# The last row of a fused attention and gated feed-forward kernel: a Newton step on another engine, an early clear, a split matmul and a moved subtraction

## The chip, the cores and the metric

The kernel runs on one core of a Trainium2 chip. A core has five engines that run their own instruction queues in order and meet at semaphores: TensorE (PE, matmuls), VectorE (DVE), ScalarE (ACT), GpSimd (POOL) and SyncE (SP, which here only issues DMAs). The metric is the device time of one execution in microseconds. Before the change it is 937.39 us, the median of three runs that lie between 937.16 and 938.22 us.

## The reference

Four sequences of 1024 tokens with 128 channels pass two layers, each a residual sum around a normalised branch:

```python
x = x + _layernorm(_L0_attn_ref(_layernorm(x), weight))
x = x + _layernorm(_L0_ffn_ref(_layernorm(x), W_r, W_k, W_v, mu_r, mu_k))
```

The first branch is attention with 16 heads of 8 channels without separate queries and keys; each head's output is 128 wide and is projected by its own 128x128 slice of `weight`. The second branch mixes each token with the one before it and gates:

```python
xr = mu_r * x + (1.0 - mu_r) * x_prev
xk = mu_k * x + (1.0 - mu_k) * x_prev
r = sigmoid(xr @ W_r.T)
k_act = square(relu(xk @ W_k.T))
out = r * (k_act @ W_v.T)
```

## The kernel before

The 4096 tokens are cut into eight rows of 512 (`RB` = 4 blocks of 128 tokens). A row takes 16 steps, one per head, so there are 128 steps (`LAST_STEP` = 127). In a step TensorE makes scores, ScalarE takes their exponential, VectorE and GpSimd's DMAs split it in a high and a low half (`e_hi`, `e_lo`), TensorE multiplies by the tokens (`ps_o`), and the result is split again (`o_hi`, `o_neg`, L1302 for the last step), projected (`ps_r`, or `ps_s` in the last step, L672 to L674), divided by its denominator (`rden`, `part`) and added to `acc`. One extra column of the projection, number 127 (`C - 1`), carries that denominator. It is "marked" and has to be zero before `acc` goes into the normalisation.

The order of work on every engine is written out by hand: one Python loop over quads (half steps) calls small functions, and each queue holds its instructions in that order. The second layer of a row is spread over the loop during the next row's steps (`row_part`). Its normalisations take mean and variance with bn_stats and bn_aggr, then an inverse root: GpSimd makes a first guess with a power (`near_inverse`, L392 and L394), VectorE improves it with one Newton step (`row_newton`, L1151 to L1163), and ScalarE or VectorE apply it. `fnw` holds these roots. Index 2 is the normalisation of the branch's output.

The eighth row has no row after it, so its second layer runs alone at the end of the program, from functions that begin with `last_`. It is handled in two halves of 256 tokens (`HALVES`, `PAIR` blocks each). On VectorE they stand in this order: two splits of the last step (`last_split`), reciprocals of the denominators (`last_invert`), the add of step 126 (L1143), and for each half the add of step 127 (L1315), a memset of the marked column (L1318), and statistics (L1329, L1334); then the means are subtracted (L1340), the root is refined (`last_root`), and `last_grow` makes the residual sum x1 (`yn`). A second normalisation gives `z`. TensorE turns `z` (L680), ScalarE copies it to `zT`, a token per column, with the column before it at the left edge. ScalarE then makes `(1 - mu) * prev` twice (L932 for the key, L933 for the gate, both into `sq`) and VectorE adds `mu * now` (`last_mix`, L1374). Key and gate matmuls (L693, L687), ScalarE's Relu, Square and Tanh (L944, L946, L938), the value matmul (L701) and the gated product (L1381) follow; the output is normalised (L1329 to L1351) with its mean subtracted on VectorE (L1340), and `last_grow` (L1356) makes the rows that SyncE stores.

Three more things stand in that tail. VectorE's Newton step for the seventh row's output normalisation comes ahead of the last splits. ScalarE applies that root (L787) between two square roots. And TensorE runs 38 matmuls that no one reads (`keep_warm`, L708) while it waits. ScalarE loads a table of functions three times (ACT_TABLE_LOAD at L952, L957 and L963): for Sqrt, Tanh and Sqrt again.

Of the kernel before, what the change touches and what calls it, by code (L numbers as in the profile page):

```python
# [5 lines left out]
F32 = mybir.dt.float32  # L6
# [6 lines left out]
P = 128  # L13
# [20 lines left out]
def sandwich(nc, x, weight, w_r, w_k, w_v, mu_r, mu_k, out):  # L34
# [22 lines left out]
    with ctx:  # L57
# [6 lines left out]
        def sem(name):  # L64
# [81 lines left out]
        mu_rest = sb("mu_rest", [P, 2], F32)  # L146
        l_x1 = yn[:, 0:RB, :]
        l_rest = flat(sq[:]).rearrange("p (i t) -> p i t", i=2)
# [47 lines left out]
        l_grown, l_z, l_turned, l_zT, l_rest_k, l_rest_r, l_mix_r, l_mix_k, rest_ok = (  # L196
            sem(f"l_{s}") for s in ("grown", "z", "turned", "zT", "rest_k", "rest_r", "mix_r", "mix_k", "rest_ok"))
# [171 lines left out]
        def _(pool):  # L369
# [75 lines left out]
            for k in range(LAST):  # L445
                if ROUNDED <= k < QUADS:
                    cast(k)
                for r, o in rows_at(k):
                    row_part(o, r)
                b, o = next_batch(k)  # L450
                if b is not None:
                    if o == 25:
                        root_batch(b)
                    if o in (PER_ROW + 3, PER_ROW + 4):
                        low_batch(b, o - PER_ROW - 3)
                    if o == PER_ROW + 20:
                        mark_batch(b)
            pool.wait_ge(mix_k, LAST_ROW)
            nc.gpsimd.tensor_copy(zT[:, 0:1], zT[:, BANK:BANK + 1]).then_inc(prev_ok, 1)
            pool.wait_ge(f_in, 80)  # L460
            nc.gpsimd.tensor_scalar(mu_rest[:], mu[:], -1.0, 1.0, ALU.mult, ALU.add).then_inc(rest_ok, 1)

        @block.tensor
        def _(pe):
# [251 lines left out]
            last_key(0)  # L716
            last_gate(0)
            last_key(1)
            last_gate(1)
            last_kv(0)  # L720
            last_kv(1)

        @block.scalar
        def _(act):
# [198 lines left out]
            def last_zT(u):  # L923
                now = zT[:, 1 + WIDE * u:1 + WIDE * (u + 1)]
                prev = zT[:, WIDE * u:WIDE * (u + 1)]
# [34 lines left out]
            for u in range(HALVES):  # L960
                last_relu(u)
                last_sigmoid(u)
            nc.scalar.activation(idle[:], consts[:, 0:1], ACT.Sqrt)  # L963
            last_sqrt(2, slice(0, RB), HALVES)

        @block.vector
        def _(dve):
# [211 lines left out]
            def row_part(o, r):  # L1179
# [9 lines left out]
                if o in (6, 16, 35):  # L1189
                    row_newton((6, 16, 35).index(o), r)  # L1190
# [105 lines left out]
            last_acc = acc[:, LAST_ROW % 2]  # L1296
            ALL = slice(0, RB)
# [13 lines left out]
            def last_add(u):  # L1311
                a = last_acc
                dve.wait_ge(l_scaled, u + 1)
                dve.wait_ge(added, LAST_STEP)
                dve.tensor_tensor(a[:, pair(u), :], a[:, pair(u), :], part[:, LAST_STEP % 2, pair(u), :],  # L1315
                                  ALU.add).then_inc(l_added, 1)
                dve.wait_ge(l_added, u + 1)
                dve.memset(a[:, pair(u), C - 1:C], 0.0).then_inc(l_full, 1)  # L1318
                dve.wait_ge(l_full, u + 1)
                last_sums(0, pair(u), a)  # L1320
# [16 lines left out]
            def last_centre(n, i, here, src, count):  # L1337
                size = here.stop - here.start
                dve.wait_ge(l_mean[i], count)
                dve.tensor_tensor(l_mid[:, n, here, :], src[:, here, :],  # L1340
                                  l_mv[:, i, here, 0:1].to_broadcast([P, size, C]), ALU.subtract).then_inc(l_mid_ok[n], 1)
# [25 lines left out]
            def last_mix(u):  # L1367
                now = zT[:, 1 + WIDE * u:1 + WIDE * (u + 1)]
                dve.wait_ge(l_zT, u + 1)
                dve.wait_ge(gate_ps, LAST_ROW)  # L1370
                dve.wait_ge(key_ps, LAST_ROW)
                for i, rest, ready in ((1, l_rest_k, l_mix_k), (0, l_rest_r, l_mix_r)):
                    dve.wait_ge(rest, u + 1)
                    dve.scalar_tensor_tensor(out=mix[:, i, wide(u)], in0=now, scalar=mu[:, i:i + 1],  # L1374
                                             in1=l_rest[:, i, wide(u)], op0=ALU.mult, op1=ALU.add).then_inc(ready, 1)
# [18 lines left out]
            last_centre(0, 0, ALL, last_acc, HALVES)  # L1394
# [12 lines left out]
            for u in range(HALVES):  # L1407
                last_gated(u)
                last_centre(1, 2, pair(u), gated, u + 1)
# [25 lines left out]
```

## Time and profile before

| | |
|---|---|
| median of three runs | 937.39 us (937.16 to 938.22) |
| the profiled execution's own time | 938.51 us |
| its span in the trace | 936.7 us |
| busy: TensorE, VectorE, ScalarE, GpSimd | 909.5, 864.2, 755.9, 213.2 us |
| L1121 on VectorE in the steps, mean of 256 | 2280 ns |
| share of the span: the same | 97%, 92%, 81%, 23% |
| chain that ended last, by engine | PE 90%, SyncE's queue 4%, DVE 2% |

The busy table says which engine is the bound over the whole span: TensorE is busy in 97% of it, and the chain of waits lies on it for 90%. In the steps, that is until about 911 us, nothing but TensorE's own work sets the pace. The last 25 us are another thing: there the engines take turns, and a chain of short dependent instructions runs from one to the next. For that stretch shares say little, and the timeline is the view to read: each line has a start, a duration, the engine and line of the kernel, what is written from what, the shape, how many instructions are merged in the line, and in brackets how long the engine sat idle before and what released it.

### The profile page before, as it was taken

How to read it: one execution, taken by the hardware profiler on the slowest of the kernel's cores; microseconds unless marked ns; L12 is line 12 of the kernel's file. 1: busy time of each engine (PE TensorE's matmuls, PEld its weight loads, DVE VectorE, ACT ScalarE, POOL GpSimd, SP SyncE). 2: the span in 40 equal slices, each digit the busy share in tenths (PEclk: the TensorE clock that was granted, in tenths of full speed). 3: DMA queues.
4: the chain of work that ended last, by engine and by line, in shares of the span. 5: the costliest groups of instructions: out<-in, count | busy, mean ns of one | idle time of the engine just before them, and what ended most of it. 6: DMA issues, size and time to landing. Idle time of an engine off the chain costs nothing.

```text
span 936.7 us, 17734 instructions
## 1 busy us (share of the span) xinstructions
PE 909.5 (97%) x6057; PEld 440.1 (47%) x6057; DVE 864.2 (92%) x1207; ACT 755.9 (81%) x1052; POOL 213.2 (23%) x344
## 2 busy tenths in 40 slices
PE   4999999999999999999999999999999999999995
PEld 2344444445444445444444454444554444544453
DVE  7999898999899999999889999999989998999977
ACT  7878788788788878888778878888878887788855
POOL 2111241221131412312122323222113131131210
PEclk9999999999999999999999999999999999999998
DMA  7999989999899988999899898899989998999830
GB/s 216 200 223 185 210 176 217 217 196 204 180 185 201 186 178 175 210 191 222 177 183 189 181 200 170 176 223 212 192 179 180 201 184 167 186 183 200 168 68 24
DMA packets 100618, 173.65 MB, mean 185 GB/s; under 512 B 21040, under 2 KB 63408, under 8 KB 100528
## 3 DMA queue, kind: packets, MB, share of 16 engines
q0 software_dynamic: 36576, 133.19, 73.9%
q1 hardware_dynamic: 63952, 39.32, 15.4%
q8 instruction: 49, 0.80, 0.3%
q14 instruction: 41, 0.34, 0.1%
HBM read 28.77 MB, written 10.49 MB: 42 GB/s over the span
## 4 chain that ended last, share of the span: by engine, by line
PE 90%; SPq 4%; DVE 2%; DMA 1%; ACT 1%; issue 1%; POOLq 0%; DVEq 0%; POOL 0%; ACTq 0%
PE ps_o L577 25%; PE ps_o L579 22%; PE ps_o L578 22%; PE ps_s L558 8%; PE ps_r L593 3%; PE ps_r L595 3%; PE ps_r L594 3%; SPq L321 2%; SPq L328 2%; PE ps_x L610 1%; PE ps_x L620 1%; PE ps_x L616 1%; DMA op_t<-scr_t 1%; ACT e_f L744 0%; DMA scr_s<-yT 0%
## 5 line engine op out<-in xcount | busy, mean ns | idle before, releaser
L1121 DVE TENSOR_TENSOR e_lo<-e_f,e_hi 128x2048 f16<-128x2048 f32 x256 | 583.7, 2280 | 33.1 <-DMA e_hi<-e_f 32.3
L744 ACT ACTIVATE e_f<-ps_s 128x2048 f32<-128x2048 f32 x256 | 481.3, 1880 | 145.6 <-PE ps_s L558 136.9
L577 PE MATMUL ps_o<-e_hi,y_hi 128*128 128x512 f16 x1024 | 391.2, 382 | 0.1
L578 PE MATMUL ps_o<-e_lo,y_hi 128*128 128x512 f16 x1024 | 388.6, 379 | 0.0
L579 PE MATMUL ps_o<-e_hi,y_lo 128*128 128x512 f16 x1024 | 388.5, 379 | 0.0
L415 POOL DMA_DIRECT2D e_hi<-e_f x254 | 137.7, 542 | 672.9 <-ACT e_f L744 601.6
L577 PEld LDWEIGHTS ps_o<-e_hi,y_hi 128*128 128x128 f16 x1024 | 99.7, 97 | 149.0 <-issue 48.0
L579 PEld LDWEIGHTS ps_o<-e_hi,y_lo 128*128 128x128 f16 x1024 | 100.3, 98 | 121.3 <-issue 0.6
L756 ACT ACTIVATE part<-ps_r,rden 128x128 f32<-128x128 f32 x500 | 142.4, 374 | 14.3 <-DVE rden L1133 14.0
L578 PEld LDWEIGHTS ps_o<-e_lo,y_hi 128*128 128x128 f16 x1024 | 100.4, 98 | 91.4 <-issue 0.9
L558 PE MATMUL ps_s<-op_t,op_s 32*128 32x512 f16 x1024 | 102.5, 388 | 4.8 <-ACT e_f L744 2.8
L1143 DVE TENSOR_TENSOR acc<-acc,part 128x512 f32<-128x512 f32 x119 | 83.5, 702 | 11.1 <-ACT part L756 10.1
L593 PE MATMUL ps_r<-w_hi,o_hi 128*128 128x128 f16 x500 | 90.2, 219 | 0.4 <-ACT part L756 0.4
L1127 DVE SCALAR_TENSOR_TENSOR o_neg<-o_hi,ps_o 128x512 f16<-128x512 f16 x127 | 85.9, 676 | 4.9 <-ACT o_hi L749 4.8
L595 PE MATMUL ps_r<-w_neg,o_neg 128*128 128x128 f16 x500 | 90.2, 219 | 0.0
L594 PE MATMUL ps_r<-w_lo,o_hi 128*128 128x128 f16 x500 | 90.2, 219 | 0.0
L749 ACT ACTIVATE o_hi<-ps_o 128x512 f16<-128x512 f32 x127 | 75.6, 596 | 1.3 <-PE ps_o L579 1.3
L558 PEld LDWEIGHTS ps_s<-op_t,op_s 32*128 32x128 f16 x1024 | 26.4, 91 | 67.4 <-issue 49.2
L593 PEld LDWEIGHTS ps_r<-w_hi,o_hi 128*128 128x128 f16 x500 | 48.9, 98 | 15.4 <-issue 0.9
L594 PEld LDWEIGHTS ps_r<-w_lo,o_hi 128*128 128x128 f16 x500 | 48.9, 98 | 14.5
L595 PEld LDWEIGHTS ps_r<-w_neg,o_neg 128*128 128x128 f16 x500 | 48.9, 98 | 0.0
L1133 DVE RECIPROCAL rden<-ps_r 128x4 f32<-128x4 f32 x125 | 21.8, 175 | 4.3 <-PE ps_r L595 4.3
(236 smaller groups left out, 421.1 us busy)
## 6 DMA issues: line engine op xcount, KB each, us to landing
e_hi<-e_f POOLq DMA_DIRECT2D x254, 512.0 KB, 4.9
op_t<-scr_t SPq DMA_DIRECT2D x496, 32.0 KB, 3.7
op_s<-scr_s SPq DMA_DIRECT2D x496, 16.0 KB, 3.4
scr_s<-yT SPq DMA_DIRECT2D x12, 256.0 KB, 4.3
scr_t<-yT SPq DMA_DIRECT2D x12, 256.0 KB, 5.1
out_dram<-res SPq DMA_DIRECT2D x7, 256.0 KB, 4.7
xs<-in_L_attn_x_dram SPq DMA_DIRECT2D x3, 512.0 KB, 6.8
w_last<-in_L_attn_weight_dram SPq DMA_DIRECT2D x1, 1024.0 KB, 11.6
```

Source lines behind the costliest of these rows:

```text
L415: nc.gpsimd.dma_start(flat(e_hi[:, ring]), flat(e_f[:, k % EF_RING])).then_inc(cast_in[ring], 16)
L558: mm = nc.tensor.matmul(ps_s[:, g, :], op_s[here, slot, q * P:(q + 1) * P], op_t[here, slot, :], start=True, stop=True)
L577: nc.tensor.matmul(dst, y_hi[:, b % 2, s, :], e_hi[:, ring, g, :], start=(q == 0 and g == 0), stop=False)
L578: nc.tensor.matmul(dst, y_hi[:, b % 2, s, :], e_lo[:, ring, g, :], start=False, stop=False)
L579: mm = nc.tensor.matmul(dst, y_lo[:, b % 2, s, :], e_hi[:, ring, g, :], start=False, stop=(q == 1 and g == 3))
L593: nc.tensor.matmul(dst, o_hi[:, j % O_RING, here], w_hi[:, j % H, :], start=True, stop=False)
L594: nc.tensor.matmul(dst, o_hi[:, j % O_RING, here], w_lo[:, j % H, :], start=False, stop=False)
L595: mm = nc.tensor.matmul(dst, o_neg[:, j % O_RING, here], w_neg[:, j % H, :], start=False, stop=True)
L744: nc.scalar.activation(e_f[:, k % EF_RING], ps_s[:], ACT.Exp, scale=1.0 / ROOT).then_inc(weighed, 1)
L756: ins = nc.scalar.activation(part[:, j % 2, i, :], projected_ps(j)[:, i * P:(i + 1) * P], ACT.Identity, scale=rden[:, j % 2, i:i + 1])
L1121: dve.tensor_tensor(flat(e_lo[:, ring]), flat(e_f[:, k % EF_RING]), flat(e_hi[:, ring]), ALU.subtract).then_inc(split, 1)
L1127: dve.scalar_tensor_tensor(out=o_neg[:, j % O_RING, :], in0=o_hi[:, j % O_RING, :], scalar=2.0 ** O_BITS, in1=ps_o[:, j % 2, :], op0=ALU.m ...
```

## The change

Five edits, all of which touch the end of the program only:

- The Newton step of the seventh row's output normalisation (six small operations) is done by GpSimd, behind its power, and is taken out of VectorE's queue.
- The marked column of `acc` is cleared once, by a memset ahead of the last splits; the adds of steps 126 and 127 then leave that column out (127 of 128 columns). The two memsets between add and statistics go. The add of step 126 moves behind the second reciprocal.
- The key is `W_k` applied to `mu * now + (1 - mu) * prev`. GpSimd scales the weights' rows beforehand by mu and by 1 - mu (`l_key_w`, in `sq`), and TensorE accumulates two matmuls, on `now` and on `prev`, which are two views of `zT`. The mixed operand of the key and ScalarE's two products go. The gate's operand is made on VectorE as `(now - prev) * mu + prev`.
- TensorE does both keys, then gate and value of the first half, then of the second. ScalarE does Relu and Square of both halves and then both Tanh.
- The last subtraction of means is done by ScalarE: VectorE negates the means (`l_neg`), ScalarE adds them as a bias to `gated` after the last table load, half 0 ahead of the last square root, half 1 behind it.

```diff
@@ gpsimd, behind the loop
+            def last_newton():
+                v, y, a, bias = (fnw[:, 2, n, :] for n in range(4))
+                pool.wait_ge(f_near[2], 2 * LAST_ROW)
+                step(nc.gpsimd.tensor_tensor(a, y, y, ALU.mult))
...
+                nc.gpsimd.tensor_scalar(bias, bias, -1.0, None, ALU.mult).then_inc(f_root[2], 1)
+            def last_key_weights():
...
+                for n, share in ((0, mu), (1, mu_rest)):
+                    nc.gpsimd.tensor_scalar(l_key_w[:, n, :], wT[:, 1, :], share[:, 1:2], None,
+                                            ALU.mult).then_inc(l_key_w_ok, 1)
+            last_newton()
+            last_key_weights()
             pool.wait_ge(mix_k, LAST_ROW)
             nc.gpsimd.tensor_copy(zT[:, 0:1], zT[:, BANK:BANK + 1]).then_inc(prev_ok, 1)
@@ tensor
             def last_key(u):
-                pe.wait_ge(l_mix_k, u + 1)
-                nc.tensor.matmul(half_ps("key", u), wT[:, 1, :], mix[:, 1, wide(u)], start=True,
-                                 stop=True).then_inc(l_key_ps, 1)
...
+                pe.wait_ge(l_zT, u + 1)
+                pe.wait_ge(l_key_w_ok, 2)
+                pe.wait_ge(prev_ok, ROWS)
+                nc.tensor.matmul(half_ps("key", u), l_key_w[:, 0, :], now, start=True, stop=False)
+                nc.tensor.matmul(half_ps("key", u), l_key_w[:, 1, :], prev, start=False, stop=True).then_inc(l_key_ps, 1)
@@ scalar
-                act.wait_ge(l_zT, u + 1)
-                act.wait_ge(rest_ok, 1)
-                nc.scalar.activation(l_rest[:, 1, wide(u)], prev, ACT.Copy, scale=mu_rest[:, 1:2]).then_inc(l_rest_k, 1)
-                nc.scalar.activation(l_rest[:, 0, wide(u)], prev, ACT.Copy, scale=mu_rest[:, 0:1]).then_inc(l_rest_r, 1)
+            def last_centre(u):
+                act.wait_ge(l_minus, u + 1)
+                act.wait_ge(l_gated, u + 1)
+                for k in range(PAIR * u, PAIR * (u + 1)):
+                    ins = nc.scalar.activation(l_mid[:, 1, k, :], gated[:, k, :], ACT.Identity, bias=l_neg[:, k:k + 1])
+                ins.then_inc(l_mid_ok[1], 1)
...
             nc.scalar.activation(idle[:], consts[:, 0:1], ACT.Sqrt)
+            last_centre(0)
             last_sqrt(2, slice(0, RB), HALVES)
+            last_centre(1)
@@ vector
-                if o in (6, 16, 35):
+                if o in (6, 16) or o == 35 and r < LAST_ROW - 1:
                     row_newton((6, 16, 35).index(o), r)
...
+            def last_clear():
+                dve.wait_ge(added, LAST_STEP - 1)
+                dve.memset(last_acc[:, :, C - 1:C], 0.0).then_inc(l_full, 1)
+            def add_near():
+                dve.wait_ge(scaled, LAST_STEP)
+                dve.wait_ge(added, LAST_STEP - 1)
+                dve.tensor_tensor(last_acc[:, :, MOST], last_acc[:, :, MOST], near_part[:, :, MOST], ALU.add).then_inc(added, 1)
...
+            def last_minus(u):
+                dve.wait_ge(l_mean[2], u + 1)
+                dve.tensor_scalar(l_neg[:, pair(u)], l_mv[:, 2, pair(u), 0], -1.0, None, ALU.mult).then_inc(l_minus, 1)
...
             def last_grow(n, i, here, dst, add_, count):
-                dve.wait_ge(l_mid_ok[n], count)
                 for k in blocks_of(here):
+                    dve.wait_ge(l_mid_ok[n], min(k // PAIR + 1, count))
...
+            last_clear()
             for u in range(HALVES):
                 last_split(u)
             last_invert(0)
-            add(LAST_STEP - 1)
             last_invert(1)
+            add_near()
```

VectorE's queue from the last reciprocal of step 126 to the statistics of the first half, in the kernel before; `fnw` is the Newton step of the seventh row, `o_neg` the last splits, L1318 the memset of the marked column:

```order
L1133 RECIPROCAL rden<-ps_r 128x4
L1151 SCALAR_TENSOR_TENSOR fnw<-fnw 128x4
L1152 TENSOR_TENSOR fnw<-fnw 128x4
L1153 SCALAR_TENSOR_TENSOR fnw<-fnw 128x4
L1163 SCALAR_TENSOR_TENSOR fnw<-fmv,fnw 128x4
L1302 SCALAR_TENSOR_TENSOR o_neg<-o_hi,ps_o 128x256 x2
L1309 RECIPROCAL rden<-ps_s 128x2
L1143 TENSOR_TENSOR acc<-acc,part 128x512
L1309 RECIPROCAL rden<-ps_s 128x2
L1315 TENSOR_TENSOR acc<-acc,part 128x256
L1318 MEMSET acc 128x2
L1329 BN_STATS l_st<-acc 128x6 x2
```

The same stretch of VectorE's queue in the changed kernel (its line numbers are higher):

```order
L1163 RECIPROCAL rden<-ps_r 128x4
L1333 MEMSET acc 128x4
L1345 SCALAR_TENSOR_TENSOR o_neg<-o_hi,ps_o 128x256 x2
L1352 RECIPROCAL rden<-ps_s 128x2 x2
L1338 TENSOR_TENSOR acc<-acc,part 128x4x127
L1358 TENSOR_TENSOR acc<-acc,part 128x2x127
L1370 BN_STATS l_st<-acc 128x6 x2
```

The four `fnw` instructions are gone, the memset stands ahead of the splits, and the add of step 126 stands behind both reciprocals.

TensorE's queue from the transpose of `z` to the end, before (`mix` in L693 is the key's operand, in L687 the gate's; `kr` is the activated key):

```order
L680 MATMUL ps_s<-ident,z 128x128 x4
L693 MATMUL ps_r<-mix,wT 128x256
L687 MATMUL ps_s<-wT,mix 128x128 x2
L693 MATMUL ps_s<-mix,wT 128x256
L687 MATMUL ps_o<-wT,mix 128x128 x2
L701 MATMUL ps_x<-wT,kr 128x128 x2
L701 MATMUL ps_o<-wT,kr 128x128 x2
```

And in the changed kernel, where `sq` holds the two scaled weights:

```order
L702 MATMUL ps_s<-ident,z 128x128 x4
L719 MATMUL ps_r<-zT,sq 128x256
L720 MATMUL ps_r<-zT,sq 128x256
L719 MATMUL ps_s<-zT,sq 128x256
L720 MATMUL ps_s<-zT,sq 128x256
L709 MATMUL ps_s<-wT,mix 128x128 x2
L727 MATMUL ps_x<-wT,kr 128x128 x2
L709 MATMUL ps_o<-wT,mix 128x128 x2
L727 MATMUL ps_o<-wT,kr 128x128 x2
```

Two key matmuls became four, they read `zT` and not `mix`, and the first half's value matmul stands ahead of the second half's gate.

## Rows read from the trace of the kernel before

**Rows 1.** Timeline, VectorE, the last row's head; columns as told above.
```profile
912.02 0.18 DVE L1133 RECIPROCAL rden<-ps_r 128x4 f32<-128x4 f32 x1 [0.79 <-PE ps_r L595]
912.66 0.16 DVE L1151 SCALAR_TENSOR_TENSOR fnw<-fnw 128x4 f32<-128x4 f32 x1 [0.46 <-POOL fnw L394]
...
913.33 0.75 DVE L1302 SCALAR_TENSOR_TENSOR o_neg<-o_hi,ps_o 128x256 f16<-128x256 f16 x2
...
914.44 0.68 DVE L1143 TENSOR_TENSOR acc<-acc,part 128x512 f32<-128x512 f32 x1
...
915.23 0.42 DVE L1315 TENSOR_TENSOR acc<-acc,part 128x256 f32<-128x256 f32 x1
915.72 0.06 DVE L1318 MEMSET acc<- 128x2 f32 x1
915.82 0.49 DVE L1329 BATCH_NORM_STATS2 l_st<-acc 128x6 f32<-128x128 f32 x2
...
917.86 0.69 DVE L1340 TENSOR_TENSOR w_raw<-acc,l_mv 128x512 f32<-128x512 f32 x1
```

**Rows 2.** Timeline, GpSimd, the power ahead of the seventh row's Newton step.
```profile
911.59 1.03 POOL L394 TENSOR_TENSOR fnw<-fnw,consts 128x4 f32<-128x4 f32 x1
```

**Rows 3.** Timeline, ScalarE, from the copy of the turned z to the second Sqrt table.
```profile
924.59 0.39 ACT L929 ACTIVATE zT<-ps_s 128x256 f32<-128x256 f32 x1 [0.88 <-PE ps_s L680]
...
927.03 0.36 ACT L944 ACTIVATE kr<-ps_r 128x256 f32<-128x256 f32 x1
927.42 0.42 ACT L946 ACTIVATE kr<-kr 128x256 f32<-128x256 f32 x1
...
928.87 0.37 ACT L938 ACTIVATE gate<-ps_o 128x256 f32<-128x256 f32 x1
929.25 1.28 ACT L963 ACT_TABLE_LOAD   x1
930.54 0.20 ACT L963 ACTIVATE idle<-consts 128x1 f32<-128x1 f32 x1
```

**Rows 4.** Timeline, TensorE, from the matmuls that nobody reads to the first values.
```profile
914.49 8.37 PE L708 MATMUL ps_x<-y_hi,ident 128*128 128x512 f16 x38
924.11 0.95 PE L680 MATMUL ps_s<-ident,z 128*128 128x128 f32 x4 [1.26 <-DVE z L1363]
926.19 0.70 PE L693 MATMUL ps_r<-mix,wT 128*128 128x256 f32 x2 [1.13 <-DVE mix L1374]
...
927.93 0.61 PE L687 MATMUL ps_o<-wT,mix 128*128 128x128 f32 x4
928.37 0.61 PE L701 MATMUL ps_x<-wT,kr 128*128 128x128 f32 x4
```

**Rows 5.** Timeline, VectorE, the output of the last row.
```profile
929.02 0.42 DVE L1381 SCALAR_TENSOR_TENSOR gated<-gate,ps_x 128x256 f32<-128x256 f32 x1 [0.69 <-PE ps_x L701]
...
930.28 0.42 DVE L1340 TENSOR_TENSOR w_raw<-gated,l_mv 128x256 f32<-128x256 f32 x1
...
932.47 0.18 DVE L1348 RECIPROCAL l_w<-l_w 128x4 f32<-128x4 f32 x1
```

**Rows 6.** Timeline, ScalarE, the last scaling, and the seventh row's output normalisation.
```profile
914.56 1.30 ACT L911 ACTIVATE part<-ps_s,rden 128x128 f32<-128x128 f32 x4 [1.18 <-DVE rden L1309]
...
918.07 1.63 ACT L787 ACTIVATE res<-gated,fnw 128x128 f32<-128x128 f32 x4
```

**Rows 7.** Timeline, GpSimd and VectorE side by side, at two places in the steps.
```profile
578.64 1.60 POOL L403 TENSOR_TENSOR y_lo<-yn,y_hi 128x512 f16<-128x512 f32 x1
579.15 1.64 DVE L1143 TENSOR_TENSOR acc<-acc,part 128x512 f32<-128x512 f32 x1
...
756.56 1.03 POOL L394 TENSOR_TENSOR fnw<-fnw,consts 128x4 f32<-128x4 f32 x1
757.03 2.26 DVE L1121 TENSOR_TENSOR e_lo<-e_f,e_hi 128x2048 f16<-128x2048 f32 x1
```

**Rows 8.** Windows: stretch, length, busy time (count) of PE, PEld, DVE, ACT, POOL; PEclk.
```profile
911.90:913.80 1.90, 0.08 (x2) 0.00 (x0) 1.22 (x7) 1.19 (x5) 1.03 (x3) 1.00 0.00 0
```

More of the change, by code:

```diff
@@ L195, in sandwich @@
         l_mid_ok = [sem(f"l_mid_ok_{i}") for i in range(2)]
-        l_grown, l_z, l_turned, l_zT, l_rest_k, l_rest_r, l_mix_r, l_mix_k, rest_ok = (
-            sem(f"l_{s}") for s in ("grown", "z", "turned", "zT", "rest_k", "rest_r", "mix_r", "mix_k", "rest_ok"))
+        l_grown, l_z, l_turned, l_zT, l_mix_d, l_mix_r, rest_ok, l_key_w_ok, l_minus = (
+            sem(f"l_{s}") for s in ("grown", "z", "turned", "zT", "mix_d", "mix_r", "rest_ok", "key_w_ok", "minus"))
         l_gate_ps, l_gate, l_key_ps, l_relu, l_key, l_kv_ps, l_gated, l_out = (
@@ L715, in _ @@
                 last_turn(u)
[L716 to L721, printed above, removed]
+            for u in range(HALVES):
+                last_key(u)
+            for u in range(HALVES):
+                last_gate(u)
+                last_kv(u)
         @block.scalar
@@ L961, in _ @@
                 last_relu(u)
+            for u in range(HALVES):
                 last_sigmoid(u)
             nc.scalar.activation(idle[:], consts[:, 0:1], ACT.Sqrt)
+            last_centre(0)
             last_sqrt(2, slice(0, RB), HALVES)
+            last_centre(1)
         @block.vector
@@ L1296, in _ @@
             last_acc = acc[:, LAST_ROW % 2]
+            last_part = part[:, LAST_STEP % 2]
+            near_part = part[:, (LAST_STEP - 1) % 2]
+            MOST = slice(0, C - 1)
+            def last_clear():
[5 more added lines that the diff above has]
+                dve.tensor_tensor(last_acc[:, :, MOST], last_acc[:, :, MOST], near_part[:, :, MOST], ALU.add).then_inc(added, 1)
             ALL = slice(0, RB)
@@ L1311, in last_add @@
             def last_add(u):
-                a = last_acc
+                here = last_acc[:, pair(u), MOST]
                 dve.wait_ge(l_scaled, u + 1)
                 dve.wait_ge(added, LAST_STEP)
-                dve.tensor_tensor(a[:, pair(u), :], a[:, pair(u), :], part[:, LAST_STEP % 2, pair(u), :],
-                                  ALU.add).then_inc(l_added, 1)
+                dve.tensor_tensor(here, here, last_part[:, pair(u), MOST], ALU.add).then_inc(l_added, 1)
                 dve.wait_ge(l_added, u + 1)
-                dve.memset(a[:, pair(u), C - 1:C], 0.0).then_inc(l_full, 1)
-                dve.wait_ge(l_full, u + 1)
-                last_sums(0, pair(u), a)
+                dve.wait_ge(l_full, 1)
+                last_sums(0, pair(u), last_acc)
                 last_moments(0, pair(u))
@@ L1335, in last_moments, with last_centre @@
                 ins.then_inc(l_mean[i], 1)
[L1337 to L1341, printed above, removed]
+            def last_centre():
+                dve.wait_ge(l_mean[0], HALVES)
+                dve.tensor_tensor(l_mid[:, 0], last_acc, l_mv[:, 0, :, 0:1].to_broadcast([P, RB, C]),
+                                  ALU.subtract).then_inc(l_mid_ok[0], 1)
+            def last_minus(u):
+                dve.wait_ge(l_mean[2], u + 1)
+                dve.tensor_scalar(l_neg[:, pair(u)], l_mv[:, 2, pair(u), 0], -1.0, None, ALU.mult).then_inc(l_minus, 1)
             def last_root(i, here, count):
@@ L1368, in last_mix @@
                 now = zT[:, 1 + WIDE * u:1 + WIDE * (u + 1)]
+                prev = zT[:, WIDE * u:WIDE * (u + 1)]
                 dve.wait_ge(l_zT, u + 1)
+                dve.wait_ge(prev_ok, ROWS)
                 dve.wait_ge(gate_ps, LAST_ROW)
[L1371 to L1375, printed above, removed]
+                dve.wait_ge(mix_k, LAST_ROW)
+                dve.tensor_tensor(mix[:, 2, wide(u)], now, prev, ALU.subtract).then_inc(l_mix_d, 1)
+                dve.wait_ge(l_mix_d, u + 1)
+                dve.scalar_tensor_tensor(out=mix[:, 0, wide(u)], in0=mix[:, 2, wide(u)], scalar=mu[:, 0:1], in1=prev,
+                                         op0=ALU.mult, op1=ALU.add).then_inc(l_mix_r, 1)
             def last_gated(u):
@@ L1408, in _ @@
                 last_gated(u)
-                last_centre(1, 2, pair(u), gated, u + 1)
+                last_minus(u)
             last_root(2, ALL, HALVES)
```

19 lines of the change are left out of this document (14 added, 5 removed).

## The prediction

> **What bounds the kernel now.** Read the page's busy table first: TensorE is busy for 97% of the span, so whatever is saved beside it in the steps is worth nothing. The change touches nothing before about 912 us. From there on only the timeline helps, engine by engine, because work passes from one engine to the next and the one that is late changes every microsecond. The reader should look in each row for its start, its duration and the bracket with what ended the idle time.
>
> Three stretches of that tail matter. First, VectorE's reciprocal of step 126 starts at 912.02, but its last splits start at 913.33, because GpSimd's power ends at 911.59 + 1.03 = 912.62 and four Newton instructions stand between [rows 1, 2]. TensorE has no work for that time. Second, the turned z lands in `zT` at 924.59 + 0.39 = 924.98 [rows 3], and the first key matmul starts at 926.19, after 1.13 of idle time that ended with VectorE's mix [rows 4]. Third, from the first gated product at 929.02 to the reciprocal of the last root at 932.47 VectorE works without a pause [rows 5]; ScalarE's last table load, 929.25 to 930.53, is hidden beside it [rows 3]. What comes after 932.47, the rest of the root, the last sum and the store, is not changed and moves with it.
>
> **The change, part one: up to the subtraction of means at 917.86.** All times are those of the profiled execution.
>
> *Newton step and clear.* Without the four `fnw` instructions VectorE goes on from the reciprocal at 912.02. Small instructions there follow each other by about 0.1 (the memset at 915.72 and the next at 915.82 [rows 1]), so the memset stands at 912.12 and the splits at 912.2: 1.13 earlier. GpSimd now needs six operations and two scalings of weights. The only GpSimd duration in the rows of the tail is the power's 1.03 [rows 2]; if each of these nine (with the 1 - mu) took that long, Newton would end by 918.8 and the weights by 921.9. ScalarE wants the root for L787 at 918.07 [rows 6], whose four take 1.63, and its next work comes only after 921; TensorE wants the weights at about 924. So even at that bound no one on the path waits.
>
> *The add of step 126.* ScalarE's last scaling starts 914.56 - 913.33 = 1.23 after the splits, so at 913.43; it had been idle since 914.56 - 1.18 = 913.38, so it is free just in time [rows 6]. Its first pair of four lands after half of 1.30, near 914.08. But the add of step 126, which lay in VectorE's idle time, now comes behind both reciprocals. The second one can start when the last projection is through, about 0.2 after L708's place, which is 914.49 - 913.33 = 1.16 behind the splits [rows 4]; that is 913.56. The add starts near 913.65 and with its 0.68 ends at 914.33; the add of step 127 follows at 914.38, not at 914.08. Before, it stood at 915.23 [rows 1]. So 0.85 is left of 1.13, and what is late next is VectorE's own add. Leaving a column out of 128 I cost at nothing: 508 of 512 elements by the same instruction.
>
> *The memsets between add and statistics.* From the add's end, 915.65, to the statistics at 915.82 there is 0.17 with a memset of 0.06 [rows 1]. Without it one wait of about 0.07 stays, so 0.10 is saved, twice, since the second half repeats the pattern: 0.20. The first part gives 0.85 + 0.20 = 1.05. ScalarE's first table load and square root keep their cover.
>
> *A cost that no row of the tail shows.* GpSimd's small operations now run beside VectorE's adds. At 578.64 GpSimd began an operation over 128x512; the add that VectorE began at 579.15 took 1.64, where its like takes 0.68 [rows 1, 7]. That is 0.96 of waiting. At 756.56, however, GpSimd's power over 128x4 ran for 1.03, and the subtraction that VectorE began at 757.03 took 2.26, no more than this line's mean in the steps of 2.28 [rows 7]. So the cost of one meeting lies between 0 and 0.96. The Newton operations have the power's shape, near the lower end; the two scalings have a quarter of the wide operation's columns, 0.24 each at most if waiting goes with columns. Three VectorE adds lie in that time. I take 0.10, an estimate from these rows, and keep 0 and 0.7 (three meetings of 0.24) as ends. First part: 0.95.
>
> The Trainium skill, "SBUF — State Buffer", section "SBUF: two separate sides", states that VectorE and GpSimd share a pair of ports under an exclusive lock, held for the whole instruction, when VectorE reads two SBUF inputs. The add at 579.15 agrees; the subtraction at 757.03, with two SBUF inputs beside a power that was not done, does not. By the rule the first part would be the first rival's below; by the row it stays 0.95.
>
> **Part two: from `zT` to the last root.** I work in the times of before and shift at the end.
>
> *Key.* The first key matmul waits for `zT` alone: 924.98 + 0.05 = 925.03, not 926.19. One matmul over 256 columns comes as two records, 0.70 long [rows 4]. Four records over 128 columns hold TensorE for 928.37 - 927.93 = 0.44, so two over 256 hold it 0.44 too; the first after idle time I take at 0.54. Two accumulated matmuls for half 0: 0.98, to 926.01; for half 1: 0.88, to 926.89, its result some 0.16 later at 927.05. The second copy to `zT` is 0.4 behind the first and so in time. If each matmul held TensorE for its whole 0.70, the second key would come at 927.83: 0.78 worse, which is the far end.
>
> *ScalarE.* Relu 0 runs at 926.21, its Square at 926.60. Relu 1 starts at 927.09, Square 1 0.39 later at 927.48 (the distance of 927.03 and 927.42), Tanh 0 0.32 after that at 927.80, to 928.17 [rows 3]. TensorE meanwhile: gate 0 from 926.89, value 0 from 927.33, gate 1 from 927.77 with its result 0.61 later at 928.38 [rows 4]. Tanh 1: 928.42. The table load starts 929.25 - 928.87 = 0.38 after it, at 928.80; the dummy Sqrt 1.29 later at 930.09; ScalarE is free at 930.29.
>
> *VectorE.* The gate's operand takes two instructions of about 0.42 (the size of L1381 [rows 5]) after `zT`, done by 926, and gate 0 is wanted at 926.89: covered by the keys. The first gated product comes behind Tanh 0, at 928.21, not at 929.02. The means are known 930.28 - 929.02 = 1.26 later, at 929.47. Instead of a subtraction of 0.42 a negation of two columns stands there, about 0.09 of VectorE's time; the second half begins at 929.56, its mean is negated at 930.82, and the root's first instruction goes at 930.91 with its reciprocal possible at 931.17.
>
> *The moved subtraction.* ScalarE has to do two Identity operations ahead of the last square root. Four of them, with scale and bias, took 1.63 [rows 6]: 0.39 apart. So 930.29 + 0.78 = 931.07 for the square root, 0.30 for its run, and the reciprocal goes at 931.41, not at 932.47. ScalarE, not VectorE, is late here, by 0.24. Half 1's subtraction runs beside the root: done near 932.2, wanted at about 932.7. The gain of part two is 932.47 - 931.41 = 1.06. If the Identities overlapped entirely, 931.17 would hold: 1.30. If they ran end to end at 0.48, the gain would be 0.88.
>
> **Sum.** 0.95 + 1.06 = 2.0. The profiled execution, 938.51, would become 936.5; it lies 1.1 above the median of the runs, so the median goes from 937.39 to 935.4. The bounds: 1.05 + 1.30 = 2.35 at best, 935.0; with 0.7 of waiting for GpSimd and end-to-end Identities, 0.35 + 0.88 = 1.2, 936.2; with the key's far end too, 0.45, 936.9, which needs all three ends at once and is left outside.
>
> **The rivals.**
> *Waiting for GpSimd decides.* VectorE's adds meet GpSimd's chain again and again. For it: the add of 1.64. Against: the subtraction beside the power. Price: three times 0.24, so 0.35 + 1.06 = 1.4, 936.0. It would show as adds well over 0.68.
> *The Newton step was never what the splits waited for.* The split needs ScalarE's copy of `ps_o` and the projection of step 126 as well. The reciprocal at 912.02 shows that the latter had just come [rows 1]; were something else late until 912.7, 0.5 of the 1.13 would go, of which the add of step 126 hides nothing. Price: 2.0 - 0.5 = 1.5, 935.9.
> *The clock falls: slower.* The unread matmuls now begin 1.13 earlier, and end at 922.86 - 1.13 = 921.73, while z is only 0.95 earlier: the gap before the transpose grows from 1.26 to about 1.44. If the granted clock then drops to its lower level, 1.2 GHz, the turn (half of 0.95 on the path), the keys (1.86) and gate 0 (0.44) take twice as long: 2.75 lost, 0.8 more than is gained: 938.2. It decides from the moment at which the clock falls inside that gap. Against it: at 911.98 to 913.81 TensorE was idle for 1.83 and the granted clock stayed at 1.00 in that stretch [rows 8]; and the idle 1.13 ahead of the keys goes.
>
> **How the numbers follow.** A difference of 0.2%, 1.87 us, is about what a measurement of this kernel can tell from none; the forecast of 2.0 lies just beyond it. The forecast's case I give 0.68, with its own range 935.0 to 935.9; waiting for GpSimd 0.16; something else ahead of the split 0.10; the clock 0.06. Below 935.52 lies some 0.8 of the first case and nothing of the others: 0.54 faster. The clock gives slower 0.05. The rest, 0.41, is no change that can be told. The range is 934.7 to 936.4: it takes in both bounds of the sum and the first two rivals.
>
> **What would show it.** Splits near 912.2 and an add of step 127 near 914.4, behind an add of step 126 that starts at 913.6; statistics right behind the adds; the first key matmul directly behind the first copy to `zT`, with no idle second key; the last table load about 1.4 before its old place; the reciprocal of the last root waiting for ScalarE's square root. A step is wrong where these are missing: adds longer than 0.7 speak for the ports, a granted clock under 1.00 between 921 and 928 for the clock, a split still at 913 for something else ahead of it. The prediction is wrong outright if the root's reciprocal stands less than 1.2 before its old place.

## The result and the profile after

The changed kernel takes 935.09 us (median of seven runs, 933.94 to 935.93), the kernel before 937.61 us (seven runs, the three of the table among them, 936.86 to 938.22). The ratio is 0.997 with a 95% interval of 0.9958 to 0.9982: 0.3% faster, 2.5 us. Forecast were 935.4 us and a gain of 2.0. In later rounds the changed kernel took 935.02 us in eight runs, against 937.85 in eighteen of the kernel before, a ratio of 0.9969 (0.9958 to 0.9979).

Executions of one kernel differ by 2 us and more, and most of that arises in the steps, long before the change. The trace of the changed kernel has its last reciprocal of step 126 at 911.19 where that of before has it at 912.02 [rows 1], though nothing ahead of it was touched. To compare tails, all that follows counts from this reciprocal to the end of the span and calls it the tail: 936.7 - 912.02 = 24.68 us before, 933.2 - 911.19 = 22.01 after. The tail is 2.67 us shorter. (A span is given to 0.1, so a tail is good to about 0.05; the times inside it are given to 0.01.)

VectorE at the head of the last row, after (timeline; same columns as in the rows of before):

```profile
911.19 0.18 DVE L1163 RECIPROCAL rden<-ps_r 128x4 f32<-128x4 f32 x1 [0.79 <-PE ps_r L617]
911.30 0.41 DVE L1345 SCALAR_TENSOR_TENSOR o_neg<-o_hi,ps_o 128x256 f16<-128x256 f16 x1
911.32 0.06 DVE L1333 MEMSET acc<- 128x4 f32 x1
...
912.74 0.68 DVE L1338 TENSOR_TENSOR acc<-acc,part 128x508 f32<-128x508 f32 x1
913.52 0.42 DVE L1358 TENSOR_TENSOR acc<-acc,part 128x254 f32<-128x254 f32 x1
913.98 0.49 DVE L1370 BATCH_NORM_STATS2 l_st<-acc 128x6 f32<-128x128 f32 x2
...
915.89 0.69 DVE L1380 TENSOR_TENSOR w_raw<-acc,l_mv 128x512 f32<-128x512 f32 x1
...
920.33 0.18 DVE L1392 RECIPROCAL l_w<-l_w 128x4 f32<-128x4 f32 x1 [0.17 <-ACT l_w L945]
```

Against [rows 1]: the splits stand 0.11 behind the reciprocal and not 1.31; the add of step 127 at 2.33 and not 3.21; the statistics 0.46 behind the add and not 0.59; the subtraction of means at 4.70 and not 5.84, which is 1.14 earlier. The last row here is of interest further down: the second root's reciprocal, at 9.14.

GpSimd meanwhile, after:

```profile
911.87 0.20 POOL L463 TENSOR_TENSOR fnw<-fnw 128x4 f32<-128x4 f32 x1
...
912.73 0.75 POOL L466 TENSOR_TENSOR fnw<-fnw 128x4 f32<-128x4 f32 x1
913.55 0.45 POOL L467 TENSOR_TENSOR fnw<-fmv,fnw 128x4 f32<-128x4 f32 x1
...
914.58 0.87 POOL L477 TENSOR_SCALAR sq<-wT,mu 128x128 f32<-128x128 f32 x1
```

The same small operation takes 0.20 or 0.75; the long one ends at 913.48, just after VectorE's add of 0.68 that began at 912.74. Here GpSimd waits, and VectorE's adds keep their 0.68 and 0.42. It is not so in every execution. In a second trace of the changed kernel the same GpSimd operation takes its 0.20, from 913.36, and VectorE's add takes 0.04 longer:

```profile
913.37 0.72 DVE L1338 TENSOR_TENSOR acc<-acc,part 128x508 f32<-128x508 f32 x1
```

The add of step 127 then stands at 2.38 and not 2.33.

TensorE from the turned z on, after:

```profile
921.79 0.95 PE L702 MATMUL ps_s<-ident,z 128*128 128x128 f32 x4 [0.97 <-DVE z L1407]
922.70 0.70 PE L719 MATMUL ps_r<-zT,sq 128*128 128x256 f32 x2
923.24 0.59 PE L720 MATMUL ps_r<-zT,sq 128*128 128x256 f32 x2
...
924.53 0.61 PE L709 MATMUL ps_s<-wT,mix 128*128 128x128 f32 x4
924.98 0.61 PE L727 MATMUL ps_x<-wT,kr 128*128 128x128 f32 x4
```

ScalarE from the copy of the turned z on, after:

```profile
922.26 0.90 ACT L953 ACTIVATE zT<-ps_s 128x256 f32<-128x256 f32 x2 [0.52 <-PE ps_s L702]
923.87 0.38 ACT L971 ACTIVATE kr<-ps_r 128x256 f32<-128x256 f32 x1 [0.71 <-PE ps_r L720]
...
926.07 0.38 ACT L965 ACTIVATE gate<-ps_o 128x256 f32<-128x256 f32 x1 [0.23 <-PE ps_o L709]
926.48 1.28 ACT L991 ACT_TABLE_LOAD   x1
927.77 0.20 ACT L991 ACTIVATE idle<-consts 128x1 f32<-128x1 f32 x1
927.88 0.68 ACT L959 ACTIVATE w_raw<-gated,l_neg 128x128 f32<-128x128 f32 x2
928.57 0.30 ACT L945 ACTIVATE l_w<-l_mv,consts 128x4 f32<-128x4 f32 x1
```

TensorE's idle 1.13 ahead of the first key [rows 4] is gone: the key starts 0.44 after the start of the copy to `zT`, before it was 1.60. And VectorE at the end, after:

```profile
925.94 0.42 DVE L1427 SCALAR_TENSOR_TENSOR gated<-gate,ps_x 128x256 f32<-128x256 f32 x1 [0.85 <-PE ps_x L727]
...
927.20 0.17 DVE L1385 TENSOR_SCALAR l_neg<-l_mv 128x2 f32<-128x2 f32 x1
...
928.97 0.18 DVE L1392 RECIPROCAL l_w<-l_w 128x4 f32<-128x4 f32 x1
```

From the first gated product to the last root's reciprocal it takes 3.03, against 3.45 in [rows 5]. From the start of the copy to `zT` to that reciprocal it is 928.97 - 922.26 = 6.71, against 932.47 - 924.59 = 7.88: 1.17 for part two. Of these, 0.75 lie ahead of the first gated product (3.68 from the copy's start, 4.43 before) and 0.42 behind it. Behind the reciprocal both tails last 4.23.

So 1.14 + 1.17 = 2.31 of the 2.67 lie in the two parts. The other 0.36 lies between them, from the first root to z, where the change edits nothing.

### The profile page after: what moved, and what is told of

It is laid out like the page before. It is cut to its first block, busy times and chain, and to the rows that moved or that the text cites. A ratio compares the mean times of both kernels' runs of the same rounds, so it can differ in the third digit from the quotient of the medians.

```text
span 933.2 us, 17750 instructions
## 1 busy us (share of the span) xinstructions
PE 908.4 (97%) x6061; PEld 440.6 (47%) x6061; DVE 863.8 (93%) x1202; ACT 755.8 (81%) x1052; POOL 213.1 (23%) x352
## 4 chain that ended last, share of the span: by engine, by line
PE 87%; DVE 4%; SPq 3%; issue 3%; DMA 2%; ACT 1%; DVEq 0%; POOL 0%; ACTq 0%; POOLq 0%
PE ps_o L599 24%; PE ps_o L601 21%; PE ps_o L600 21%; PE ps_s L580 8%; PE ps_r L615 3%; PE ps_r L617 3%; PE ps_r L616 3%; SPq L322 1%; SPq L329 1%; DVE e_lo L1151 1%; DMA e_hi<-e_f 1%; PE ps_x L632 1%; PE ps_x L642 1%; PE ps_x L638 1%; ACT e_f L769 1%
## 5 line engine op out<-in xcount | busy, mean ns | idle before, releaser
L395 POOL TENSOR_TENSOR fnw<-fnw,consts 128x4 f32<-128x4 f32 x21 | 25.1, 1198 | 1.6
```

## The experiments

The tail is the measure, since it does not move with the steps: the kernel before, traced again, had 24.67, the changed kernel again 22.08, of whose 0.07 the longer add makes 0.05. Runs given without a median below are one execution each, so their tails are compared and not their times.

| kernel | tail, us | splits | add of step 127 | second root | first gated product | last root |
|---|---|---|---|---|---|---|
| before | 24.68 | 1.31 | 3.21 | 10.63 | 17.00 | 20.45 |
| before, again | 24.67 | 1.31 | 3.21 | 10.64 | 17.00 | 20.46 |
| changed | 22.01 | 0.11 | 2.33 | 9.14 | 14.75 | 17.78 |
| changed, again | 22.08 | 0.11 | 2.38 | 9.19 | 14.79 | 17.82 |
| Newton on VectorE | 23.33 | 1.40 | 3.63 | 10.44 | 16.05 | 19.08 |
| key as before | 24.16 | 0.11 | 2.33 | 9.15 | 16.85 | 19.89 |
| means on VectorE | 22.50 | 0.11 | 2.37 | 9.19 | 14.79 | 18.24 |
| before, queue shifted | 25.44 | 1.31 | 3.20 | 10.27 | 17.80 | 21.25 |
| before, gaps filled | 24.65 | 1.31 | 3.20 | 10.63 | 16.99 | 20.44 |
| add in the middle | 21.85 | 0.12 | 2.19 | 9.00 | 14.61 | 17.64 |
| more work for GpSimd | 25.05 | 0.11 | 2.33 | 10.92 | 17.74 | 20.77 |
| no unread matmuls | 23.58 | 0.11 | 2.33 | 9.14 | 16.35 | 19.38 |
| other order | 21.86 | 0.11 | 2.38 | 9.19 | 14.60 | 17.63 |
| other order, add in the middle | 21.63 | 0.11 | 2.18 | 8.99 | 14.41 | 17.44 |

All times count from the reciprocal of step 126; "root" is the root's reciprocal on VectorE.

### The Newton step back on VectorE

```diff
-                if o in (6, 16) or o == 35 and r < LAST_ROW - 1:
+                if o in (6, 16, 35):
                     row_newton((6, 16, 35).index(o), r)
...
-            last_newton()
             last_key_weights()
```

> The changed kernel with the seventh row's Newton step back on VectorE, in its old place. If the Newton step was all that held the splits, they start 1.3 us after the reciprocal of step 126 and not 0.1, and the tail grows from 22.0 to about 23.2 us. If something else holds the splits too (ScalarE's copy of the product, the projection of step 126), less than 1.0 comes back.

The splits start at 1.40 and the tail is 23.33, 1.32 longer. With it they stand where they stood before, without it 0.11 behind the reciprocal: it was what held them, and the rival that named something else ahead of them falls. It is worth a little more here than in the kernel before, since the add of step 126 stays behind the second reciprocal and follows the shift in full.

### The key as before

```diff
+                    nc.scalar.activation(l_rest[:, 1, wide(u)], prev, ACT.Copy, scale=mu_rest[:, 1:2])
+                    nc.scalar.activation(l_rest[:, 0, wide(u)], prev, ACT.Copy, scale=mu_rest[:, 0:1])
...
-                nc.tensor.matmul(half_ps("key", u), l_key_w[:, 0, :], now, start=True, stop=False)
-                nc.tensor.matmul(half_ps("key", u), l_key_w[:, 1, :], prev, start=False, stop=True)
+                nc.tensor.matmul(half_ps("key", u), wT[:, 1, :], mix[:, 1, wide(u)], start=True, stop=True)
```

> The changed kernel with the key as before: ScalarE's two products, the mixed operand on VectorE, one matmul for each half, and the old order of keys, gates and Tanh. By the rows of before the first gated product then comes 4.4 us after the copy to zT starts, in the changed kernel 3.7: the tail grows by 0.75 to 22.8 us. If the moved subtraction on ScalarE is the bound behind it, less than 0.4 comes back.

The tail grew by 2.15, far over either expectation. In this execution the granted clock fell as well. Windows of the key's kernel (stretch, length, busy time of PE, PEld, DVE, ACT, POOL with counts, then the granted clock as a share of full speed):

```profile
922.50:923.20 0.70, 0.00 (x0) 0.00 (x0) 0.50 (x2) 0.70 (x3) 0.00 (x0) 1.00 0.00 0
923.50:926.50 3.00, 3.00 (x12) 2.66 (x12) 1.56 (x4) 2.40 (x7) 0.00 (x0) 0.51 0.04 13
```

and its TensorE timeline:

```profile
921.15 0.95 PE L698 MATMUL ps_s<-ident,z 128*128 128x128 f32 x4 [0.99 <-DVE z L1404]
923.24 0.94 PE L711 MATMUL ps_r<-mix,wT 128*128 128x256 f32 x2 [1.14 <-DVE mix L1415]
...
924.83 1.06 PE L711 MATMUL ps_s<-mix,wT 128*128 128x256 f32 x2
```

The second half's key matmul, 0.70 long in the kernel before, takes 1.06 there; 0.51 is the lower level, 1.2 GHz. So the size of the key's part can't be read from this total. What the trace does give ahead of the fall: the first key starts 923.24 - 921.63 = 1.61 after the copy to `zT`, as in the kernel before (1.60), and 1.16 later than in the changed kernel.

### The means back on VectorE

```diff
-            last_centre(0)
             last_sqrt(2, slice(0, RB), HALVES)
-            last_centre(1)
...
-                dve.tensor_scalar(l_neg[:, pair(u)], l_mv[:, 2, pair(u), 0], -1.0, None, ALU.mult)
+                dve.tensor_tensor(l_mid[:, 1, pair(u), :], gated[:, pair(u), :],
+                                  l_mv[:, 2, pair(u), 0:1].to_broadcast([P, PAIR, C]), ALU.subtract)
```

> The changed kernel with the last subtraction of means back on VectorE. If VectorE's work between the first gated product and the last root sets the end, it takes 3.45 us again and not 3.0, and the tail grows by 0.4 to 22.4 us. If ScalarE's table load and square root set the end, the tail stays within 0.1 of 22.0.

The tail is 22.50, and from the first gated product to the last root it is 3.45 again, 0.42 more than in the changed kernel: VectorE's own work sets that stretch. ScalarE, forecast to be late by 0.24, is nearly in time: in the changed kernel its square root starts at 928.57, with the means known at 928.54, and 0.07 is lost against VectorE's own earliest time.

### The 0.36 between the parts

```diff
+            for _ in range(8):
+                step(dve.memset(l_w[:, 0, 0, :], 0.0))
             batch_sums(0, range(HALF))
```

The kernel before, unchanged:

> The kernel before, once more, for its trace. In its first trace the reciprocal of the second root starts 0.45 us after ScalarE's square root ended (0.40 of it without any releaser), in the changed kernel's trace 0.10. Theory A, it belongs to the program: the 0.45 shows again, and the tail (from the reciprocal of step 126 to the end) is 24.7 us. Theory B, it was an accident of one execution: about 0.1 there and a tail of 24.3.

And with eight small memsets at the head of VectorE's queue:

> The kernel before with eight memsets of four columns at the head of VectorE's queue, while it waits for the first input: every later instruction of VectorE stands eight places further on. Theory A1, the 0.35 us without a releaser ahead of the second root's reciprocal hang on a place in VectorE's queue of instructions: they move to another instruction or vanish. Theory A2, they hang on what happens there (ScalarE's square root with a table load right behind it): they stay at that reciprocal, 0.45 behind the square root.

The kernel before, again (timeline, ScalarE's square root and VectorE's reciprocal):

```profile
919.92 0.30 ACT L920 ACTIVATE l_w<-l_mv,consts 128x4 f32<-128x4 f32 x1 [2.21 <-DVE l_mv L1334]
...
920.67 0.18 DVE L1348 RECIPROCAL l_w<-l_w 128x4 f32<-128x4 f32 x1 [0.52 <-ACT l_w L920]
```

With the queue shifted:

```profile
921.34 0.30 ACT L920 ACTIVATE l_w<-l_mv,consts 128x4 f32<-128x4 f32 x1 [2.20 <-DVE l_mv L1336]
...
921.73 0.18 DVE L1350 RECIPROCAL l_w<-l_w 128x4 f32<-128x4 f32 x1 [0.17 <-ACT l_w L920]
```

The wait of 0.45 between the square root's end and its reader belongs to the program: it shows a second time to the hundredth, and a third time in the kernel before with its gaps filled (below; 0.46). Eight instructions ahead of everything take it away, to 0.09, with the same square root and the same table load behind it. So it hangs on a place in VectorE's queue of instructions. The change altered the instructions that stand on VectorE ahead of this place, and so lost the pause without meaning to. The list of DMA transfers shows what happens there. In the three traces with the pause, one packet of a queue of the kind "instruction" (41 packets with 0.34 MB in the whole span, so 8.3 KB each) runs 0.70 behind the start of the late reciprocal, in the first trace of the kernel before at 923.35 (DMA view of 923 to 924: queue, kind, packets, MB, share of 16 engines):

```profile
q14 instruction: 1, 0.01, 3.3%
```

With eight instructions more on VectorE this packet runs 1.68 ahead of that reciprocal, while the queue's other packet in the tail keeps its place, 6.9 behind the reciprocal of step 126. So it goes with VectorE's instructions. In the two traces of the changed kernel it runs 1.4 and 1.1 behind the second root's reciprocal, and there is no pause. That ties the pause to the fetch of VectorE's instructions; how the fetch makes the reciprocal late isn't shown. The Trainium skill, "Runtime: NRT & Kernel Launch", section "Instruction fetch mechanics", states that an engine's instructions are fetched by its own DMA queue in blocks of 256, and that crossing a block is mostly hidden. The trace agrees that instructions come by transfers of their own; here one goes with 0.36 us that were not hidden.

This shifted kernel's tail is nevertheless 0.77 longer than before's, and its clock fell as well: 0.50 from 925.20 to 928.00, a key at 1.22 in place of 0.70.

### The add of step 126 in the middle

```diff
             last_invert(0)
+            add_near()
             last_invert(1)
-            add_near()
```

> The changed kernel with the add of step 126 between the two reciprocals of the last step, as before. If that add is what holds the add of step 127 (0.4 us between ScalarE's first pair and it), the add of step 127 comes 0.2 us earlier and the tail is 21.8 us. If the second pair's scaling, which then comes later, is the bound, the tail stays at 22.0.

The add of step 127 comes at 2.19 and not 2.33, the tail is 21.85. The add of step 126, moved behind the second reciprocal by the change, was what held it, by 0.14 to 0.16; the second pair's scaling, now later, finds cover.

### More work for GpSimd

```diff
             last_newton()
+            pool.wait_ge(f_in, 80)
+            pool.wait_ge(f_ready, 2)
+            for _ in range(4):
+                step(nc.gpsimd.tensor_tensor(flat(wf[:]), flat(wT[:]), flat(wT[:]), ALU.mult))
             last_key_weights()
```

> The changed kernel with four more GpSimd multiplications over 128x384 (their product goes nowhere) between the Newton step and the scaling of the weights, beside VectorE's adds and the subtraction of means. If an operation of GpSimd holds VectorE's adds up, as at 579 us of the kernel before, adds and subtraction there last up to 1 us longer and the tail grows by 0.5 to 2 us. If only GpSimd waits, VectorE's durations stay within 0.1 and the tail at 22.0; the weights are still in time, for the first key is at 11.5 us of the tail.

Timeline, GpSimd's four multiplications and VectorE beside them:

```profile
915.25 3.92 POOL L484 TENSOR_TENSOR wf<-wT 128x384 f32<-128x384 f32 x4
...
915.63 0.73 DVE L1362 TENSOR_TENSOR acc<-acc,part 128x254 f32<-128x254 f32 x1
...
917.19 1.30 DVE L1384 TENSOR_TENSOR w_raw<-acc,l_mv 128x512 f32<-128x512 f32 x1
918.41 0.79 DVE L1394 TENSOR_SCALAR l_w<-l_mv,ws 128x4 f32<-128x4 f32 x1
```

The add of 0.39 takes 0.73, the subtraction of 0.69 takes 1.30, the small operation of 0.22 takes 0.79. The first root is 1.52 later than in the changed kernel. So wide operations of GpSimd do hold VectorE up; the change's own are small and cost 0 or 0.05 in its two traces. The Trainium skill, "SBUF — State Buffer", section "SBUF: two separate sides", states that the two engines share ports under an exclusive lock; the trace agrees for the two-input add and subtraction. The rest of the 3.04 is 0.26 more up to the second root, where GpSimd's scalings of the weights then ran beside VectorE, and after that the clock: TensorE's gap ahead of the transpose was 2.77, and the clock 0.56 from 924 to 926 and 0.58 from 926 to 928.

### Without the unread matmuls

```diff
-WARM = 38
+WARM = 0
```

> The changed kernel without the 38 matmuls that nobody reads. TensorE then stands idle for about 9 us ahead of the transpose of z. If the clock is what a gap there costs, its granted clock falls, the transposes, keys, gates and values run at the lower level, and the tail grows by 1.5 to 3 us, about the 2.75 of the forecast's rival. If the clock stays, the tail is 22.0.

Windows of this kernel:

```profile
919.00:922.00 3.00, 0.29 (x2) 0.29 (x2) 2.62 (x15) 1.78 (x3) 0.00 (x0) 0.50 0.01 3
922.00:925.00 3.00, 2.98 (x9) 2.09 (x8) 2.18 (x6) 0.81 (x3) 0.00 (x0) 0.50 0.00 0
925.00:927.00 2.00, 2.00 (x14) 1.80 (x14) 0.23 (x1) 1.56 (x5) 0.00 (x0) 0.88 0.41 116
```

The clock is at its lower level until after 925 and then rises, so the price is 1.57, not the 2.75 of the rival, which took keys and gate at the lower level throughout.

### The gaps filled, and the changed kernel again

```diff
-WARM = 38
+WARM = 42
...
                 last_turn(u)
+            keep_warm(4)
             last_key(0)
```

(in the kernel before)

> The kernel before with TensorE's two idle gaps in the tail filled by matmuls that nobody reads: 42 and not 38 ahead of the transpose of z, and four between the transpose and the first key. Nothing else differs, so its undisturbed tail is that of before, 24.7 us. Theory C: the gaps are where the clock falls; filled, all executions have 0.997 or more and stay below 938 us, and where the kernel before's own executions lie at 938 to 940 the median is 1 to 2 us lower than theirs. Theory D: same times and clocks as the kernel before.

> The changed kernel again, beside the kernel before in the same rounds, for the clock that each execution was granted over its span. In the rounds so far the kernel before had clocks from 0.995 to 0.999 (936.5 to 940.1 us, the longer the lower), the changed kernel and its two successors 0.998 or 0.999. Theory C, part of the gain is that the clock no longer falls in the tail: all executions of the changed kernel at 0.998 or more and within 2 us, and the ratio further from 1 the more of before's executions lie at 0.996 or less. Theory D, the tail is 2.7 us shorter and that is all: before and changed spread alike, 2.7 us apart.

| | runs | median, us | mean granted clock, runs at 0.996 or less |
|---|---|---|---|
| before | 18 | 937.85 | 6 |
| before, gaps filled | 11 | 937.97 | 0 |
| changed | 8 | 935.02 | 0 |

The mean clocks went roughly as theory C says: with the gaps filled, or with the change, no execution lies at 0.996 or less (one of the changed kernel at 0.997, under the 0.998 expected), while a third of before's do. But the mean also counts the end of the span, when TensorE has no work left: the run with the means on VectorE has 0.997 though its clock is 1.00 up to TensorE's last matmul, and the same holds for both traces of the kernel before. So a low mean doesn't show where the clock fell. The tail with the gaps filled is 24.65, as expected. And the times did not go as theory C says: five of the eleven filled executions lie above 938, and filled against before is 0.9998 (0.9989 to 1.0007). The mean of before's six executions at the low clock is 938.2, of its other twelve 937.6, which makes 0.2 for the average of all, less than the steps' own spread. On the chip of the next experiment eight of before's eleven executions were at 0.996 or less, at 938.4 to 940.1 us, the other three at 936.5 to 937.5; there the clock may have counted. How much of that difference is the clock's is left open.

### Another order, and both

```diff
-            for u in range(HALVES):
-                last_key(u)
-            for u in range(HALVES):
-                last_gate(u)
-                last_kv(u)
+            last_key(0)
+            last_gate(0)
+            last_key(1)
+            last_kv(0)
+            last_gate(1)
+            last_kv(1)
...
-            last_centre(0)
             last_sqrt(2, slice(0, RB), HALVES)
+            last_centre(0)
             last_centre(1)
```

(and on ScalarE the Tanh of a half behind its Square)

> The changed kernel with TensorE in the order key 0, gate 0, key 1, value 0, gate 1, value 1, ScalarE with Tanh of a half right behind its Square, and both subtractions behind the last square root. If Tanh 0 behind both Squares is what holds the first gated product, that comes 0.3 us earlier and the tail is 21.7 us; in the time 0.3 us, too little for five rounds to tell alone. If ScalarE's chain is moved and not shortened, the tail stays at 22.0.

> The changed kernel with both: the add of step 126 between the reciprocals, and the order of keys, gates and Tanh of the run before this. If the two gains add, the tail is 21.5 us and the time about 934.6, 3.0 us (0.32%) below the kernel before. If one hides the other, 21.7.

The order alone has a tail of 21.86, 0.15 less than the changed kernel's and not 0.3; with the add in the middle 21.63, 0.38 less and not 0.5. The order's own trace has the longer add of 0.72, though: against the second trace of the changed kernel, which has it too, it gains 0.22. In time, 934.15 and 934.47 us against 938.52 for the kernel before on that chip: ratios 0.9953 (0.9941 to 0.9966) and 0.9957 (0.9945 to 0.9969). The two can't be told apart in time, and the tails alone, one trace each, say that both beat the changed kernel. The ratios overstate the gain if the low clocks of before's executions on that chip cost time.

## Why the prediction was right or wrong

**Direction and size.** Forecast 935.4 and a gain of 2.0; measured 935.09 and 2.5, with 2.67 in the tail. The likeliest case held. But the gain was sized a quarter too small, and 0.36 of the 2.67 come from a pause that the prediction did not have: that is luck. The two parts that it did work out gave 2.31, close to the 2.35 that it named as the best.

**Newton step and clear.** Forecast 1.13, in the trace 1.20; undoing the Newton step costs 1.32. The rival that something else held the splits is refuted.

**The add of step 126.** Forecast: 0.85 of it left, VectorE's own add late next. In the trace 0.88, and the run with the add in the middle shows that it was this add.

**The memsets.** Forecast 0.20 for both halves. The statistics moved from 0.59 behind the first add to 0.46, and from that add to the subtraction of means it is 0.26 less; the whole first part gave 1.14, where 1.05 stood before the deduction.

**Waiting for GpSimd.** This is a term that was mis-sized: 0.10 was taken off for it. In the first trace VectorE's durations show none, as GpSimd waited instead; in the second trace, and in those with the means on VectorE and with the other order, the add of step 126 took 0.72 and the add of step 127 came 0.04 to 0.05 later. What decides which engine waits isn't shown: GpSimd's operation is recorded 0.01 ahead of the add in all of them. The upper end was real, though, as the run with wide operations shows.

**The key.** The start 0.05 after `zT`, the two keys at 0.98 and 0.88: in the trace 0.97 and 0.86. Undoing it was spoilt by the clock, so what the key is worth is shown by the trace alone: 1.17 for part two with a forecast of 1.06, 0.75 of it up to the first gated product.

**ScalarE late by 0.24.** A term that was mis-sized: two Identities take 0.68 and not 0.78 (each 0.39 long, the second 0.30 behind the first), and they start 0.11 behind the start of the dummy Sqrt and not 0.20. ScalarE's square root starts as the means are known; 0.07 is lost.

**The clock.** As a rival to the changed kernel it did not come, but not for the reason given. The gap ahead of the transpose, forecast to grow to 1.44, was 0.97, against before's 1.26 [rows 4], since z came 1.49 earlier and not 0.95, and 0.36 of that is the lost pause. The granted clock stayed at 1.00 up to TensorE's last matmul in both traces of the changed kernel. The row that the prediction held against a fall, an idle stretch of 1.83 at a clock of 1.00 [rows 8], was no sign of safety: in two experiments that kept the old gap ahead of the key, with a gap of 0.91 and 0.99 ahead of the transpose, the clock fell to 0.50 and 0.51. In the two traces of the kernel before it did not.

**What was missed altogether.** The 0.36 ahead of the second root. The trace of before showed VectorE idle there beyond ScalarE's square root, no edit stood near, and the prediction has no word of it.

## What to carry to other kernels

Where a chain of short instructions runs from engine to engine, take the span from a fixed event near the change to the end; here it repeated within 0.07 us, while the whole time moves by 2 us. The change's small work on GpSimd beside VectorE cost 0 or 0.05 in its two traces, four wide operations 1.52. And look at every pause that no releaser explains before counting an edit: adding or removing instructions can move it.

## What the runs showed of the hardware that was not expected

- A pause of 0.36 us on VectorE that depends on how many instructions stand ahead of it in its queue: 0.45 from ScalarE's end to the reciprocal in two traces of the same program, 0.09 with eight instructions more. A packet of the instruction queue runs 0.70 behind the late reciprocal.
- The granted clock fell to 0.50 in or right behind the second of two idle gaps of about 1 us (0.99 and 1.14, 0.91 and 1.13) with transposes of 0.95 between them, and in two executions of the kernel before, whose tail is almost the same (1.26 and 1.13), it did not. A key matmul then takes up to 1.22 in place of 0.70.
- GpSimd's operation of 0.20 took 0.75 beside a VectorE add of 0.68, and in other executions 0.20 beside an add of 0.72; with four wide operations on GpSimd it was VectorE's add that took 0.73 in place of 0.39, and even an operation over four columns with one tensor input 0.79 in place of 0.22.
